# Four buffers for the scaled rows of an expert, and who waits for the add into the sums

**Trace summary.** One profiled execution on the slowest core, in us unless ns is written; L12 is line 12 of the kernel. 1 busy time (PEld: TensorE's weight loads), 2 busy tenths in 40 slices (PEclk: granted clock), 3 DMA queues, 4 the chain that ended last, 5 costly groups with the idle time before them and its releaser, 6 DMA issues.

```text
span 552.9 us, 9429 instructions
## 1 busy us (share of the span) xinstructions
PE 447.3 (81%) x2672; PEld 279.5 (51%) x2672; DVE 340.2 (62%) x915; ACT 220.6 (40%) x584; POOL 269.1 (49%) x246
## 2 busy tenths in 40 slices
PE   3879583388888989888898888889389799979957
PEld 1554433145555555555555445578133385646536
DVE  5799998735454544545555544531847747768774
ACT  2454413144434444344445443430174643443422
POOL 6161200506666756667666666731165122357663
PEclk9898696569999979999999999999689989999998
DMA  8521494418988879898888888933500000000002
GB/s 314 200 107 47 125 307 106 126 57 224 242 236 230 223 185 240 214 250 231 232 231 223 239 226 221 231 40 84 198 1 1 0 0 1 2 2 2 1 2 76
DMA packets 46052, 78.50 MB, mean 142 GB/s; under 512 B 11129, under 2 KB 26841, under 8 KB 45337
## 3 DMA queue, kind: packets, MB, share of 16 engines
q1 hardware_dynamic: 32552, 52.72, 30.2%
q0 software_dynamic: 13472, 25.44, 21.5%
HBM read 62.37 MB, written 14.97 MB: 140 GB/s over the span
## 4 chain that ended last, share of the span: by engine, by line
PE 35%; POOL 28%; issue 22%; ACT 5%; DVE 5%; DMA 3%; POOLq 0%; DVEq 0%; ACTq 0%
PE ps L1433 25%; POOL routed L608 16%; POOL big L601 11%; PE ps L1719 3%; PE ps L1738 3%; DMA routed<-big 2%; PE ps L1438 1%; DVE big L1410 1%; ACT big L884 1%; PE ps L1731 1%; DMA big<-routed 1%; DVE stats L976 1%; DMA xs<-in_x 1%; ACT xnT L719 1%; ACT big L882 1%
## 5 line engine op out<-in xcount | busy, mean ns | idle before, releaser
L1433 PE MATMUL ps<-big 128*128 128x32 bf16 (+5 forms) x1152 | 234.9, 353 | 20.4 <-ACT big L811 12.9
L1433 PEld LDWEIGHTS ps<-big 128*128 128x128 f32 (+3 forms) x1152 | 152.6, 164 | 81.5 <-ACT big L811 30.4
L601 POOL DMA_INDIRECT big<-tok_tab,big x64 | 63.6, 993 | 112.1 <-ACT big L811 77.4
L608 POOL DMA_INDIRECT routed<-big x64 | 102.0, 1594 | 33.0 <-issue 18.5
L1146 DVE SCALAR_TENSOR_TENSOR big<-big,ps 128x176 f32<-128x176 f32 x64 | 21.6, 338 | 87.0 <-ACT big L806 87.0
L1433 PE MATMUL ps<-xnT,big 128*128 128x512 f32 (+1 forms) x104 | 56.6, 705 | 4.5 <-ACT big L747 2.4
L811 ACT ACTIVATE big<-ps,big 128x256 f32<-128x256 f32 x64 | 30.3, 474 | 73.1 <-DMA routed<-big 64.6
L801 ACT ACTIVATE big<-ps 128x256 f32<-128x256 f32 x64 | 24.6, 384 | 59.0 <-PE ps L1438 58.6
L1154 DVE COPY big<-ps 88x256 f32<-88x256 f32 x64 | 26.8, 419 | 33.9 <-PE ps L1547 33.5
L1438 PE MATMUL ps<-cst,big 128*128 128x128 f32 x144 | 29.0, 288 | 17.4 <-DMA big<-tok_tab,big 14.6
L1433 PEld LDWEIGHTS ps<-xnT,big 128*128 128x128 f32 (+1 forms) x104 | 22.6, 224 | 33.1 <-issue 31.5
(11 more groups left out here) (196 smaller groups left out, 653.8 us busy)
## 6 DMA issues: line engine op xcount, KB each, us to landing
big<-in_w SPq DMA_DIRECT2D x64, 352.0 KB
big<-in_w SPq DMA_DIRECT2D x64, 160.0 KB
big<-q_dram SPq DMA_DIRECT2D x144, 32.0 KB
big<-idx_dram POOLq DMA_DIRECT2D x4, 1024.0 KB, 6.7
routed<-big POOLq DMA_DIRECT2D x2, 1152.0 KB, 10.4
big<-routed SPq DMA_DIRECT2D x4, 512.0 KB, 5.7
q_dram<-big SPq DMA_DIRECT2D x24, 64.0 KB, 1.8
tok_tab<-xn SPq DMA_DIRECT2D x1, 1280.0 KB, 8.2
```

What stands on the lines that cost most here:

```text
L601: nc.gpsimd.indirect_dma_start(xe[:, e % SLOTS, :], None, tok_tab, bass.IndirectOffsetOnAxis(ap=sidx[:, e:e + 1], axis=0))\
L608: nc.gpsimd.indirect_dma_start(routed[e % 2], bass.IndirectOffsetOnAxis(ap=sidx[:, e:e + 1], axis=0), ye[:, e % 2, :], None, compute_op=AL ...
L1433: last = nc.tensor.matmul(o, w, m, start=(n == 0), stop=(n == len(pairs) - 1))
```

**Timings so far.**

| what | value |
|---|---|
| median of 3 runs | 555.18 us (552.7 to 558.36) |
| profiled execution, its own time | 555.0 us |
| its span, first to last instruction | 552.9 us |
| mean granted TensorE clock | 0.92 |
| PE busy, VectorE, GpSimd, ScalarE | 447.3, 340.2, 269.1, 220.6 us |
| DMA traffic | 78.5 MB, 142 GB/s over the span |

**Reference program.**

```python
scores = softmax(xf @ gate_w.T)                # 1024 tokens, 64 experts
gate_vals, idx = top_k(scores, 6)
buf = ...                                      # for each expert up to 128 token numbers, empty slots -> N
xe = xpad[buf]                                 # (64, 128, 256): gathered rows
h  = silu(xe @ w1.T) * (xe @ w3.T)             # hidden width 176
ye = h @ w2.T                                  # (64, 128, 256)
routed = sum over a token's 6 experts of gate * ye
out = routed + shared_expert(xf)
```

**Change tried.**

`ye` gets four buffers in place of two. `scale_out(e)` then writes over the rows of expert e - 4, and its wait is set back to the add of that expert. GpSimd's wait for add e - 2 stays where it is and is now the only one that holds the order of two adds into one table. So that ACT's count is positive from the start, each table is filled by two DMAs (`FILLS` = 2), the 1024 token rows and the 128 rows for empty slots, and all counts go up by one fill. `SLOTS` moves to the top of the file.

```diff
+SLOTS = 4
...
-        ye = v3(carve(2 * D), 2, D)
+        ye = v3(carve(SLOTS * D), SLOTS, D)
...
+        FILLS = 2
...
-        SLOTS = 4
...
-                sp.wait_ge(s_sc[i], 16 * (1 + E // 2))
+                sp.wait_ge(s_sc[i], 16 * (FILLS + E // 2))
...
-                nc.gpsimd.dma_start(routed[i].rearrange("(r p) d -> p r d", p=P),
-                                    zero[:, 0:D].rearrange("p (a d) -> p a d", a=1).broadcast_to([P, PAD // P, D]))\
-                  .then_inc(s_sc[i], 16)
+                for rows in (slice(0, N), slice(N, PAD)):
+                    n = (rows.stop - rows.start) // P
+                    nc.gpsimd.dma_start(routed[i][rows, :].rearrange("(r p) d -> p r d", p=P),
+                                        zero[:, 0:D].rearrange("p (a d) -> p a d", a=1).broadcast_to([P, n, D]))\
+                      .then_inc(s_sc[i], 16)
...
                 pool.wait_ge(s_y, e + 2)
-                pool.wait_ge(s_sc[e % 2], 16 * (1 + e // 2))
+                pool.wait_ge(s_sc[e % 2], 16 * (FILLS + e // 2))
                 nc.gpsimd.indirect_dma_start(routed[e % 2], bass.IndirectOffsetOnAxis(ap=sidx[:, e:e + 1], axis=0),
-                                             ye[:, e % 2, :], None, compute_op=ALU.add)\
+                                             ye[:, e % SLOTS, :], None, compute_op=ALU.add)\
...
                 act.wait_ge(s_yp, e + 1)
                 act.wait_ge(s_sc[u % 2], free)
-                nc.scalar.activation(ye[:, u % 2, :], PS[3][:, 0:D], ACT.Copy, scale=gate).then_inc(s_y, 1)
+                nc.scalar.activation(ye[:, u, :], PS[3][:, 0:D], ACT.Copy, scale=gate).then_inc(s_y, 1)
...
-                scale_out(g * SLOTS + u, u, g * 32 + 16 * (1 + u // 2), gate)
+                scale_out(g * SLOTS + u, u, g * 32 + 16 * (FILLS - 1 + u // 2), gate)
```

**Effect.** The changed kernel takes 530.12 us (median of 4 runs, 528.44 to 532.78) where the kernel before, run beside it, takes 555.83 (552.7 to 558.36). The ratio is 0.96, with an interval of 0.9551 to 0.9649; the quotient of the two medians would be 0.954. The forecast was 531, its range 517 to 548.

What follows compares the result with a forecast made beforehand. The round from add to scaling to add was taken as the bound, with DMA transfers next at 3.56 us an expert: 59 x (3.964 - 3.56) = 23.8 us, other terms nothing, so 555.0 - 23.8 = 531.2, said as 531; range 517 to 548.

Steps and rivals of the forecast that it cites:

- The add's round: Add to scaling to add: 3.82 us an expert before; after the change, on GpSimd alone, 2.8 us an expert.
- The sum: Expert loop: turn from 3.964 to 3.56 us over 59 turns, a gain of 23.8 us, giving 531 us.
- The transfers are thus the next bound: DMA engines in the expert loop: 3.49 us of packets an expert at a share of 0.98, so 3.56 us.
- both rounds: Per expert after the change: gather landing to next gather of that parity 3.23 us, add to add on GpSimd 2.8.
- give part of it back: Rival, chance 0.16: in the expert loop gathers land later, at 5.95 us; gain 12.6 us, time 542 us.
- The floor: Expert loop: lower bound of 3.23 us an expert, without jitter.
- The rival in which the transfers don't bind: Rival, chance 0.15: PE, GpSimd and the gathers share the expert loop's bound at 3.30 us an expert; 516 us.
- GpSimd's wait at nothing: GpSimd's wait for add e - 2 was priced at no cost, with 1.5 us to spare.
- The fills: Ahead of the loop on GpSimd: two more DMAs cost some 2.3 us, hidden under 13.94 us idle; priced at nothing.
- The signs named ahead: Expert loop profile: ACT's add waits a few us, adds 3.45 to 3.75 apart, GpSimd's landing waits under some 10.
- Bytes and queues: Expert loop transfers: at the skill's 358 GB/s an expert's bytes need 2.5 us, so they would be no bound.

Runs made afterwards that it cites:

- four tables: Changed kernel with four tables of sums, so GpSimd waits for the add four experts back and not two; 528.48 us, ratio 0.9505.
- swap: Changed kernel with ACT's scaling of expert e put ahead of its copy of transposed rows for expert e + 2; 527.53 us, ratio 0.9518.

**Why the prediction was right, and where not.**

- *The add's round bounds the kernel before.* Right, and shown: putting ACT's wait back alone returns 554.44 and a turn of 3.912.
- *The sum.* 3.56 us a turn was forecast and 3.554 measured, 23.8 us of gain and 24.2 measured. The number was hit by luck. It was 3.49 / 0.98, and both terms were off: the same bytes (254 x 3.554 = 903 KB) held an engine 0.95 x 3.554 = 3.38 us an expert and not 3.49, and the share was 0.95 and not 0.98. With 3.49 and the share that came, it would have been 3.67. The two misses cancelled.
- *"The transfers are thus the next bound", as 3.49 us of packets an expert at a share of 0.98.* This step failed as put. The share is no ceiling: it held 1.05, and 14.5% more bytes (128 KB are 131 thousand bytes, on 904 thousand) cost 5.8% of the turn and not 14.5%. In its place stand later landings, of adds and gathers at once, and I had priced both rounds with the landings of before. The median of all 64 gathers went from 4.5 to 4.9, and their round comes to 3.24, where I had 3.23 from a median over 48 gathers that was too high. The add's round, which I put last at 2.8, comes nearest to the turn: in groups 2 to 13 the adds of experts 4g + 1 and 4g + 3 land after 6.9 and 5.4 us in the median, all taken, and with 0.77 after each that is, as an estimate, (6.9 + 5.4 + 2 x 0.77) / 4 = 3.46 us for the odd table. Adds are also the largest share of the chain. Yet four tables bring only 0.04, so no single round explains 3.55, and what takes over from what stays open in part. The later gathers go with the pace and not with the new buffers: with ACT's wait put back, the same bytes at a turn of 3.912 landed in 4.4 us. My rival "give part of it back" named this mechanism, with 5.95 where the view gives 5.4.
- *The floor.* The rival in which the transfers don't bind was priced at 3.30 a turn, from PE's 3.23 and some jitter. The two kernels with half the first weights and no swap have 3.298 and 3.299.
- *GpSimd's wait at nothing.* Mis-sized. I forecast under 10 us of waits and there are 19.1 ahead of adds. (The 22.5 of an expectation holds 3.4 us in 10 gaps ahead of gathers, 0.34 each, where 0.30 stands with nothing to wait for.) Two reasons: GpSimd needs 0.77 us from a landing to the next add (0.76 to 0.83 in all 14 waits) where I took 0.3, and the 6.7 that I took for the longest landing is over 32 of the 64 adds. Over all, taken as the gathers were, the longest took 7.3 us before and 8.1 after. My 0.3 was 5.59 less a median landing and no reading; in the trace of the kernel before, ACT starts 0.13 or 0.18 us after a landing in 46 of its 47 waits of over half a us. What the wait costs is small all the same: without it the turn is 0.04 shorter.
- *The fills.* Nothing, as said; two more issues cost 0.91 us and not 2.3, under 11.41 us of idle time.
- *The signs named ahead.* ACT's waits for adds gone, the share 0.95 (0.93 to 1.0 was said), adds 3.54 us apart from add 3 to add 59 (134.38 to 332.85), gathers later by 0.5 in the view (0.4 over all 64) and adds by 0.2 (5.5 to 5.7, taken in the same way), PE's waits for gathers 20.7 after 16.1: as said. GpSimd's waits: not.
- *Bytes and queues.* By the Trainium skill (DMA: Bandwidth & Descriptors, Bandwidth) the bytes of an expert at some 358 GB/s would not have bound. The runs agree so far that 288 GB/s were reached, so 254 was no limit of that kind. The same page of the Trainium skill (Issuing engines are not separate DMA queues) says that DMAs of SP and GpSimd run on the same 16 engines and interleave. The runs agree: 128 KB more an expert on SP's queue moved the median of GpSimd's 64 gathers from 4.9 to 5.75.

**What to carry to other kernels.**

When a wait is removed from a loop, work out every other loop that goes through the same queues with the latencies that the faster pace will cause, not with those of the slow one: the landings here grew with the pace (4.4 and 4.5 us at turns of 3.91 and 3.96, 4.9 at 3.55, all with the same bytes). A busy share of the DMA engines near 1 came here with longer landings and not with a wall; one run with fewer bytes and one with more tell the two apart. A median of landings can leave out many of them, so two medians are compared over the same transfers. And an experiment that loosens one wait by moving an instruction can carry a floor of its own, so try it again with the suspected bound taken away before it is read as a no.

**What the runs showed of the hardware.**

GpSimd starts an indirect DMA 0.30 us after the instruction before it when nothing holds it, and 0.77 us after a landing that it waited for (191.21 to 191.98), where ACT starts 0.13 to 0.18 after one. The DMA share as the profile counts it, a sum of packet times over 16 engines, can stay above 1: 1.05 over 195 us.
